# State-space direct term: scaled by ScalarE from the transposed norm and transposed back into the output bank, in place of split products with a diagonal

**Profile.** How to read it: one execution, slowest core, us unless ns; L and a number is a source line. 1 busy time by engine, 2 the same in 40 slices (tenths; PEclk the granted TensorE clock), 3 DMA queues, 4 the chain that set the end, 5 groups by cost and what they waited for, 6 DMA issues and landing times.

```text
span 563.4 us, 9232 instructions
## 1 busy us (share of the span) xinstructions
PE 525.9 (93%) x3004; PEld 378.2 (67%) x3004; DVE 385.5 (68%) x614; ACT 298.6 (53%) x508; POOL 161.6 (29%) x348
## 2 busy tenths in 40 slices
PE   3678999999999999999998899899999979999996
PEld 3366555455654566545643588698988968898986
DVE  2367777767779776777776446977778896646443
ACT  1222667657567665677677545345424743354442
POOL 3026573301003000474831045405142163031200
PEclk9989999789999999999999999999999989999999
DMA  8964446523344432444202320000000000101011
GB/s 209 311 100 67 83 69 124 102 40 52 64 76 68 66 50 47 73 77 77 38 2 76 101 106 1 1 2 0 0 0 1 1 0 2 39 0 37 1 37 38
DMA packets 20898, 31.55 MB, mean 56 GB/s; under 512 B 5440, under 2 KB 11328, under 8 KB 20096
## 3 DMA queue, kind: packets, MB, share of 16 engines
q1 hardware_dynamic: 20864, 31.12, 26.5%
HBM read 11.83 MB, written 2.10 MB: 25 GB/s over the span
## 4 chain that ended last, share of the span: by engine, by line
PE 76%; DVE 11%; ACT 4%; issue 3%; DMA 2%; SPq 1%; POOL 1%; DVEq 0%; ACTq 0%; POOLq 0%
PE bank L1252 50%; PE banks L1252 22%; DVE STK L1076 3%; DMA WRAW<-in_wqkv 2%; PE banks L368 2%; PE bank L1325 1%; DVE XH L361 1%; DVE STAT L343 1%; ACT STK L956 1%; DVE MX L1069 1%; DVE XN L376 1%; ACT PT L887 1%; DVE X L1200 1%; ACT PT L949 1%; SPq L452 1%
## 5 line engine op out<-in xcount | busy, mean ns | idle before, releaser
L1252 PE MATMUL bank<-STK 128*128 128x256 f32 (+1 forms) x1024 | 214.4, 325 | 5.1 <-ACT PT L887 2.8
L1252 PEld LDWEIGHTS bank<-STK 128*128 128x128 f32 (+1 forms) x1024 | 146.5, 191 | 71.1 <-ACT PT L887 49.6
L887 ACT ACTIVATE PT<-bank 128x512 f32<-128x512 f32 x256 | 148.1, 596 | 64.8 <-PE bank L1252 55.4
L1069 DVE TENSOR_REDUCE MX<-banks 128x2 f32<-128x1024 f32 x128 | 154.9, 1218 | 32.7 <-PE banks L1252 32.0
L1252 PE MATMUL banks<-XN,STK 128*128 128x512 f32 x384 | 101.6, 403 | 0.7 <-ACT STK L956 0.4
L1076 DVE TENSOR_TENSOR STK<-PT,STK 128x512 fp32r<-128x512 f32 (+1 forms) x68 | 57.1, 843 | 63.3 <-ACT STK L956 63.2
L949 ACT ACTIVATE PT<-banks,VEC_SB 128x512 f32<-128x512 f32 x64 | 44.1, 689 | 98.7 <-PE banks L1252 96.6
L1252 PE MATMUL banks<-STK 65*128 65x512 f32 x256 | 83.1, 407 | 2.6 <-DMA STK<-SRCK 2.0
L1252 PEld LDWEIGHTS banks<-XN,STK 128*128 128x128 f32 x384 | 69.2, 191 | 16.9 <-ACT STK L956 3.9
L1252 PE MATMUL bank<-PT,AO 128*32 128x512 f32 x512 | 69.9, 619 | 0.0
L1252 PEld LDWEIGHTS banks<-STK 65*128 65x128 f32 x256 | 49.1, 195 | 9.8 <-issue 2.3
(11 more groups left out here) (128 smaller groups left out, 538.5 us busy)
## 6 DMA issues: line engine op xcount, KB each, us to landing
STK<-SRCQ SPq DMA_DIRECT2D x128, 64.0 KB, 2.3
STK<-SRCK SPq DMA_DIRECT2D x128, 64.0 KB, 2.3
PT<-in_wmod SPq DMA_DIRECT2D x1, 2560.0 KB, 13.9
X<-in_x SPq DMA_DIRECT2D x4, 512.0 KB, 13.8
WRAW<-in_w SPq DMA_DIRECT2D x2, 1024.0 KB, 4.9
PT<-in_w SPq DMA_DIRECT2D x2, 1024.0 KB, 7.7
out_y<-X SPq DMA_DIRECT2D x8, 256.0 KB, 2.1
WRAW<-in_wqkv SPq DMA_DIRECT2D x1, 768.0 KB, 10.2
```

Source lines behind the costliest of these rows:

```text
L887: a.activation(PTV[:, kt, j, :], bank[4 + j % 2], ACT.Exp, scale=SCALE).then_inc(exp_done, 1)
L1069: v.reduce_max(MX[:, (s // 4) % 2, s % 4, 2 * half:2 * half + 2], PS1[:, 2 * half:2 * half + 2, :], AX_X).then_inc(s1_free, 1)
L1252: return nc.tensor.matmul(out_, lhsT, rhs, start=start, stop=stop, skip_group_check=True)
```

**Old kernel.**

- median of 3 runs: 563.9 us (563.49 to 572.67)
- span of the profiled execution: 563.4 us
- PE busy: 525.9 us (93%)
- DVE busy: 385.5 us (68%)
- ACT busy: 298.6 us (53%)
- POOL busy: 161.6 us (29%)
- chain that ended last: PE 76%, DVE 11%, ACT 4%

**Task.**

```python
def _s5(u, Lam_re, Lam_im, B_re, B_im, C_re, C_im, D_diag, log_step):
    ...
    _, xs = jax.lax.associative_scan(binop, (A, Bu), axis=1)
    Cc = C_re + 1j * C_im
    return 2.0 * jnp.einsum('blp,dp->bld', xs, Cc).real + D_diag * u

y_mod = _ln(y) * (1 + scale_a[:, None]) + shift_a[:, None]
a_y = _s5(y_mod, Lam_re, Lam_im, B_re, B_im, C_re, C_im, D_diag, log_step)
y = y + gate_a[:, None] * a_y
```

**Change tried.** The diagonal and its two split parts go. ScalarE makes SKIP = (norm * scale + shift) * D * gate at `ft` 2 straight from the banks of the transposed norm, by a scale and a bias that GpSimd computes once (SKIP_AB). At the outputs TensorE transposes SKIP back into the output bank (8 transposes a frame), and the gated products are added on top. SKIP takes two stretches of AO, in part those of the diagonal.

```diff
--- before.py
+++ after.py
@@ -166,6 +166,7 @@
         ONE_S = sb("ONE_S", [P, KT, B])
         AB = sb("AB", [P, 4, 2, KT, B])
         DG = sb("DG", [P, KT, B])
+        SKIP_AB = sb("SKIP_AB", [P, 2, KT, B])
         STAT = sb("STAT", [P, TT, 6])
         MV = sb("MV", [P, TT, 2])
         VE = sb("VE", [P, TT])
@@ -208,11 +209,10 @@
         BB = AO[:, 3072:3584].rearrange("p (m n) -> p m n", m=2)
         WC = AO[:, 3584:4096].rearrange("p (m n) -> p m n", m=2)
         WGF = AO[:, 4096:4608].rearrange("p (m n) -> p m n", m=2)
-        DGF = AO[:, 4608:4864].rearrange("p (k n) -> p k n", k=KT)
         BBT = AO[:, 5120:5632].rearrange("p (m n) -> p m n", m=4)
         WB = WQ[:, 0:1024].rearrange("p (s m n) -> p s m n", s=2, m=4)
         WG = WQ[:, 1024:2048].rearrange("p (s m n) -> p s m n", s=2, m=2)
-        DGP = WQ[:, 2048:2560].rearrange("p (s k n) -> p s k n", s=2, k=KT)
+        SKIP = AO[:, 4096:6144].rearrange("p (k a t) -> p k a t", k=KT, a=2)[:, :, 1, :]
 
         PS = [ctx.enter_context(nc.psum_tensor(f"bank{i}", [P, 512], F32)) for i in range(4, 8)]
         PS1 = ctx.enter_context(nc.psum_tensor("banks0_3", [P, 4, 512], F32))
@@ -286,7 +286,7 @@
         s5_tables, s5_inputs = sem("s5_tables"), sem("s5_inputs")
         s5 = {n: sem(f"{n}_s5") for n in
               ("t_full", "xnf", "xn_hi", "xn_ready", "bu_full", "t1", "t2", "rot", "scan", "cyf", "cy_hi", "cy_lo",
-               "wgf", "wg_hi", "wg_lo", "out_full", "out_free", "bb_t", "bbt", "wb_hi", "wb_lo")}
+               "wgf", "wg_hi", "wg_lo", "skip", "out_full", "out_free", "bb_t", "bbt", "wb_hi", "wb_lo")}
 
 
         MT_FIRST = 4
@@ -721,9 +721,11 @@
 
                 pool.wait_ge(mt_ready, len(MT_PARTS))
                 link(affine(1, M_SCALE1, M_SHIFT1, "ln2_w", "ln2_b"))
-                g.tensor_scalar(AB[:, 2, 0, :, :], mt(M_SCALE2), 1.0, None, ALU.add)
                 g.tensor_copy(AB[:, 2, 1, :, :], mt(M_SHIFT2))
-                g.tensor_tensor(DG[:, :, :], mt(M_GATE_A), over_b("d_diag"), ALU.mult)
+                link(g.tensor_scalar(AB[:, 2, 0, :, :], mt(M_SCALE2), 1.0, None, ALU.add))
+                link(g.tensor_tensor(DG[:, :, :], mt(M_GATE_A), over_b("d_diag"), ALU.mult))
+                g.tensor_tensor(SKIP_AB[:, 0, :, :], AB[:, 2, 0, :, :], DG[:, :, :], ALU.mult)
+                g.tensor_tensor(SKIP_AB[:, 1, :, :], mt(M_SHIFT2), DG[:, :, :], ALU.mult)
                 link(g.tensor_scalar(ONE_S[:, :, :], mt(M_SCALEF), 1.0, None, ALU.add))
                 link(g.tensor_scalar(AB[:, 3, 0, :, :], mt(M_SCALEC), 1.0, None, ALU.add))
                 link(g.tensor_tensor(AB[:, 3, 0, :, :], AB[:, 3, 0, :, :], ONE_S[:, :, :], ALU.mult))
@@ -789,9 +791,6 @@
                 for i in range(2):
                     g.tensor_tensor(WGF[:, i, :], WC[:, i, :],
                                     GATE_A[:, bass.ds(j, 1), :].rearrange("p a n -> p (a n)"),
-                                    ALU.mult).then_inc(s5["wgf"], 1)
-                for k in range(KT):
-                    g.tensor_tensor(DGF[:, k, :], IDENT[:, :], DG[:, k, bass.ds(j, 1)].to_broadcast([P, P]),
                                     ALU.mult).then_inc(s5["wgf"], 1)
 
             def output_bias(f, layer):
@@ -963,10 +962,13 @@
                             act.wait_ge(s5["t_full"], 2 * j + (k + 1))
                             a.activation(XNF2[:, k, :], bank[T_BANK + k], ACT.Identity, bias=ab(2, 1, k, j),
                                          scale=ab(2, 0, k, j)).then_inc(s5["xnf"], 1)
+                        for k in range(KT):
+                            a.activation(SKIP[:, k, :], bank[T_BANK + k], ACT.Identity,
+                                         bias=SKIP_AB[:, 1, k, bass.ds(j, 1)],
+                                         scale=SKIP_AB[:, 0, k, bass.ds(j, 1)]).then_inc(s5["skip"], 1)
                     if with_s5 and ft == 3:
-                        act.wait_ge(s5["wgf"], 4 * j + 4)
+                        act.wait_ge(s5["wgf"], 2 * j + 2)
                         a.activation(WG[:, 0, :, :], WGF[:, :, :], ACT.Copy).then_inc(s5["wg_hi"], 1)
-                        a.activation(DGP[:, 0, :, :], DGF[:, :, :], ACT.Copy).then_inc(s5["wg_hi"], 1)
                     if with_s5 and ft == 5:
                         for m in range(2):
                             act.wait_ge(s5["cyf"], 2 * j + (m + 1))
@@ -1169,9 +1171,8 @@
                     v.tensor_tensor(T1, bank[S5_BANK], TAB_C, ALU.mult).then_inc(s5["t1"], 1)
                     dve.wait_ge(s5["bu_full"], 2 * j + 2)
                     v.tensor_tensor(T2, bank[S5_BANK + 1], TAB_S, ALU.mult).then_inc(s5["t2"], 1)
-                    dve.wait_ge(s5["wg_hi"], 2 * j + 2)
+                    dve.wait_ge(s5["wg_hi"], j + 1)
                     lo_of(WG[:, 1, :, :], WGF[:, :, :], WG[:, 0, :, :]).then_inc(s5["wg_lo"], 1)
-                    lo_of(DGP[:, 1, :, :], DGF[:, :, :], DGP[:, 0, :, :]).then_inc(s5["wg_lo"], 1)
                 if ft == 5:
 
                     dve.wait_ge(s5["rot"], j + 1)
@@ -1496,17 +1497,17 @@
 
             def s5_outputs_pe(j):
 
-                pe.wait_ge(s5["wg_lo"], 2 * j + 2)
+                pe.wait_ge(s5["wg_lo"], j + 1)
                 pe.wait_ge(s5["cy_lo"], 2 * j + 2)
                 for tt in range(TT):
                     at, into = slice(tt * P, (tt + 1) * P), bank[S5_BANK + tt // 2]
                     c0 = D * (tt % 2)
-                    parts(into[:, c0:c0 + D], [(lambda p, m=m: CYP[:, m, p, at], lambda q, m=m: WG[:, q, m, :])
-                                               for m in range(2)], stop=False)
                     for k in range(KT):
-                        op = parts(into[:, c0 + k * P:c0 + (k + 1) * P],
-                                   [(lambda p: XN2[:, k, p, at], lambda q: DGP[:, q, k, :])],
-                                   start=False, stop=k == KT - 1)
+                        nc.tensor.matmul(into[:, c0 + k * P:c0 + (k + 1) * P], SKIP[:, k, at], IDENT[:, :],
+                                         start=tt % 2 == 0 and k == 0, stop=False, is_transpose=True,
+                                         skip_group_check=True)
+                    op = parts(into[:, c0:c0 + D], [(lambda p, m=m: CYP[:, m, p, at], lambda q, m=m: WG[:, q, m, :])
+                                                    for m in range(2)], start=False)
                     if tt % 2 == 1:
                         op.then_inc(s5["out_full"], 1)
 
@@ -1526,6 +1527,8 @@
                     if with_s5 and ft == 2:
                         transpose_norm(norm_s5(f), s5["t_full"])
                     if with_next and ft == 5:
+                        if with_s5:
+                            pe.wait_ge(s5["skip"], 2 * f)
                         transpose_norm(norm_next(f, with_s5), ffn["t_full"])
                 down(f, layer, FT - 2)
                 down(f, layer, FT - 1)
```

**Outcome.** The kernel now needs 0.63% less time.

The changed kernel takes 561.7 us (median of 20 runs) against 565.2 us for the kernel before (20 runs). The ratio is 0.9937, with a 95% interval of 0.991 to 0.9965: about 3.5 us less, faster by more than the noise and by less than 2%.

The account below looks back on a forecast made before the run. The prediction took TensorE's work to bound the state-space frames, except at frame starts, where it waits for VectorE. Savings of 0.7 + 0.7 + 1.0 + 1.7 + 0.3 = 4.4 us gave 559.5 us, between 556.3 and 562.7.

Parts of the forecast that it names:

- TensorE's own saving: In the four state-space frames TensorE loses 24 matmuls and gains 8 transposes: 1.7 us a frame, 6.9 us over four.
- GpSimd and VectorE shut each other out at the frame starts: At the next frame's start VectorE's first low part stretches to 1.64 us beside GpSimd's bias add, ending 0.56 us after it.
- 0.7 us at the starts of frames 2 and 3: Between frames 1 and 2, and 2 and 3: 0.7 us saved each, GpSimd's chain moving forward only by the diagonal's 0.76 us.
- 1.0 us in frame 4, for the diagonal: In frame 4 TensorE waits 2.27 us for XH behind GpSimd: 1.0 us saved for the diagonal alone, nothing from the outputs.
- 1.7 us after frame 4: After frame 4 no such wait stands, so TensorE's whole saving of 1.7 us counts.
- 0.3 us at frame 1: At frame 1's start the change saves perhaps 0.3 us.
- ScalarE's added passes cost nothing: ScalarE gets about 1.1 us more a frame, off the path, as TensorE wants the tile behind it several microseconds later.
- A clock that drops for longer in frame 4: Shorter outputs only lengthen TensorE's frame 4 wait, dropping its clock longer; ScalarE's passes delay low parts: about 566 us.

**Why the forecast of about 4.4 us came out at 3.9 us in the stretch and 3.5 us in the time.**

**The main cause.** The change takes 1.77 us of work from TensorE in each of four frames, 7.1 us in all, and brings 3.9 us in the stretch of these frames and 3.5 us in the time, because three of the four following frames start behind other engines. In two of them GpSimd's output bias add of 2.4 us keeps VectorE from the first low part of the frame. With this add moved out of the way, in a kernel with the change and in one without, the change was worth 5.35 us in the stretch where it acts (an estimated 6.4 us with one dip of the clock put back), instead of 3.90 us, and 2.11 and 1.81 us in the two stages instead of 0.71 and 0.73 us. In the third, the first frame of the second layer, next to nothing came of the 1.77 us: 0.14 us, and 0.08 us with the add moved.

In the time the forecast was 559.5 us, between 556.3 and 562.7 us, and 561.7 us was measured. Of the 2.2 us between them 1.2 us are the kernel before, which took 565.15 us over 20 runs and not the 563.9 us of three, and 1.0 us is the saving.

**TensorE's own saving: right.** The forecast was 24 products less 8 transposes, 1.7 us a frame. The outputs went from 5.50 to 3.73 us in every frame, that is by 1.77 us. The transposes into a bank that matmuls then add to cost about 0.1 us each, as the norm's transposes do.

**GpSimd and VectorE shut each other out at the frame starts: right.** The forecast read this from one low part that took 1.64 us beside the bias add. With the change the low part came 1.1 us earlier relative to the add (0.2 instead of 1.3 us after its start) and took 2.72 us, ending again about 0.55 us after the add. With the add elsewhere it took 0.69 us, and TensorE's wait of 1.08 us was gone. The Trainium skill ("SBUF — State Buffer", section "Who interferes with whom") says of the pair of ports that VectorE and GpSimd share that whoever issues first has it "for the whole instruction; the other **fully blocks**", and that a `tensor_tensor` with both inputs in SBUF contends with GpSimd's reads. These numbers agree: the low part reads two SBUF tiles, and the add reads X.

**0.7 us at the starts of frames 2 and 3: the size right (0.71 and 0.73 us), its reason only half.** The forecast said that the start moves by what the diagonal's multiplication takes from GpSimd's chain, 0.76 us. Between these two kernels it did: counted from the previous transposes the add began 0.70 us earlier in both frames, and the low part ended 0.55 us after it as before. But the saving does not hang on this multiplication. With this multiplication put back into the changed kernel the two stages lost only 0.04 and 0.09 us. With it taken out of the kernel before they gained only 0.38 and 0.31 us. What happens depends on the order of arrival. The low part and the rows XH, 0.7 and 1.4 us of VectorE, have to pass around one add of 2.4 us, and TensorE's `down` of 1.43 us follows the low part, the transposes both `down` and XH. When the add comes first, it holds the low part and `down` waits 1.08 us. When the low part comes first, the add holds XH and the transposes wait 1.11 us. Both orders end at nearly the same time. The forecast took the first order as given, and that it stayed so was partly luck.

**1.0 us in frame 4, for the diagonal: wrong, it was 0.15 us.** This is the term that was mis-sized. That the shorter outputs give nothing here was right: `down` starts 20.24 us after the last transposes of frame 3 in the kernel before and 20.23 us in the changed one, and also in both kernels with the bias add moved. At this change of layers VectorE makes the low parts of the new layer's second weights, and `down` needs them. Its row goes from the low parts of the first weights over the residual and the statistics to those of the second weights, and the last output bank is done before it gets there. In both kernels `down` starts 0.10 us after the last of these low parts, that of the first hidden tile, although the profile names nothing that it waited for (`issue`). So the whole 1.77 us of TensorE turned into a wait of 2.54 us instead of 0.77 us. What was missed is the order again. The diagonal did leave GpSimd's chain, and counted from the previous transposes the bias add ended 0.81 us earlier. But, starting earlier, it held the second of the four XH operations instead of the fourth, and two more had to follow, in 0.65 us. The timelines of VectorE and GpSimd, before and then changed:

```profile
453.65 4.06 DVE L361 TENSOR_SCALAR XH<-X,MV,RSTD 128x256 f32<-128x256 f32 x4
...
455.22 2.34 POOL L806 TENSOR_TENSOR X<-X,AO 128x1024 f32<-128x1024 f32 x1
```

```profile
453.91 3.91 DVE L361 TENSOR_SCALAR XH<-X,MV,RSTD 128x256 f32<-128x256 f32 x4
454.65 2.37 POOL L805 TENSOR_TENSOR X<-X,AO 128x1024 f32<-128x1024 f32 x1
```

The add ends at 457.56 us before, and XH 0.15 us later; changed, the add ends at 457.02 us and XH 0.80 us later, so XH gained only 0.16 us. From the start of `down` to the transposes it is 3.94 and 3.80 us, and 1.50 us where the add was moved away.

**1.7 us after frame 4: right, and 0.3 us short.** The stage got 2.00 us shorter: 1.77 us from the outputs and 0.2 us from a wait in front of a later `down` that shrank from 0.81 to 0.60 us. No state-space work lies in the next frame, and its bias add comes later.

**0.3 us at frame 1: the size right by luck.** The stage gained 0.32 us, as the difference of a loss and a gain that were not forecast. Without the diagonal in front the bias add fell in among the four XH operations, which took 4.09 instead of 2.23 us, so that the transposes waited 2.94 instead of 1.08 us and came 1.85 us later in the stage. Then two later waits, of 0.31 and 1.46 us, were gone, and from these transposes to the next ones it took 12.30 instead of 14.47 us.

**ScalarE's added passes cost nothing: right.** From the transposes that feed them to the next ones it is 12.05 us before and 12.06 us changed in frame 2, and 12.07 and 12.06 us in frame 3.

In sum the stages gave 0.32 + 0.71 + 0.73 + 0.14 + 2.00 = 3.90 us. The total came near the forecast of 4.4 us since 0.3 us too little after frame 4 made up for part of the 0.9 us too much in frame 4.

**A clock that drops for longer in frame 4, the strongest way to the other side: it happened, and cost nothing.** In the kernel before the granted clock was still full during `down` and fell with the transposes; in the changed one it was 0.56 from `down` on, for about twice as long. The table by stretch, before and then changed:

```profile
453.70:457.70 4.00, 1.67 (x12) 1.49 (x12) 4.00 (x6) 1.27 (x2) 3.78 (x4) 1.00 0.00 0
457.70:461.70 4.00, 3.94 (x15) 3.42 (x16) 3.93 (x14) 1.55 (x2) 1.50 (x2) 0.57 0.00 0
```

```profile
454.00:457.90 3.90, 2.57 (x13) 2.31 (x13) 3.90 (x5) 1.27 (x2) 2.95 (x2) 0.56 0.02 4
457.90:461.80 3.90, 3.90 (x14) 3.44 (x15) 3.83 (x13) 2.69 (x4) 1.48 (x2) 0.56 0.00 0
```

The added part of the drop made `down` last 2.55 instead of 1.67 us, but TensorE had to wait for XH behind it anyway. The rest was there before: from the transposes to the next ones the frame took 13.71 us before and 13.72 us changed. So the forecast's fear of a longer drop was right, and its price was not.

What stays open is what decides whether the clock drops in frame 4. It did in the kernel before, the changed one and the changed one with the diagonal kept on GpSimd. It did not where the diagonal was made once, after waits of nearly the same length as in the kernel before, nor in the changed kernel with the add moved, where `down` had waited the same 2.54 us as in the changed one. One trace of each kernel cannot say whether this belongs to a kernel or to an execution.

**What to carry to other kernels.**

Before counting a saving on the busiest engine, look at what its next wait would be: here each of three frame starts hung on an operation of another engine that had hardly any slack, and of 1.77 us a frame 0.7 us or next to nothing arrived. Where VectorE and GpSimd work on SBUF at the same moment, draw the order in which their operations arrive rather than adding up one engine's chain, because taking an operation out may only change which of the others is held. If such an add is needed late, as a residual's bias is, try it where the other engine has slack, and look at what it meets there: moved, it made the changed kernel 0.9825 of the kernel before (interval 0.9751 to 0.9899) instead of 0.9937, though TensorE then waited 2.25 us for low parts that the add met elsewhere.

**What the runs showed of the hardware.**

- Among several VectorE operations in a row, GpSimd gets in between single instructions. At the change of layers three low parts, two of 128x1024 and one of 128x512 (the row shows the first form), took 4.02 us beside GpSimd's two products, which took 3.15 us where they take 1.43 us in other frames. One by one the low parts took 1.22, 1.76 and 1.21 us, and each product started while a low part was running and ended while the next was:

```profile
449.96 4.02 DVE L1078 TENSOR_TENSOR STK<-PT,STK 128x1024 fp32r<-128x1024 f32 x3
450.29 3.15 POOL L792 TENSOR_TENSOR AO<-AO,GATE_A 128x256 f32<-128x256 f32 x2
```

- Two float32 transposes of 128x128 and the six float32r matmuls of 256 columns behind them, into one bank, kept a pace of 0.93 us. The six matmuls alone took 0.76 us at the most before (411.21 to 411.97), so passing between the two kinds showed no cost beyond the transposes' own 0.1 us each.
- TensorE's granted clock fell to 0.56 or 0.57, as a mean over stretches of 4 us, in frame 4, which is near its lower level of 1.2 GHz. In the kernel before it fell at the transposes, after waits of 0.77 and 2.27 us; in the changed one already in `down`, after one wait of 2.54 us. Around it the changed kernel had the full clock:

```profile
450.00:454.00 4.00, 1.54 (x6) 0.92 (x6) 4.00 (x5) 1.18 (x2) 4.00 (x4) 1.00 0.00 0
461.80:471.60 9.80, 9.80 (x62) 8.81 (x60) 5.59 (x11) 4.50 (x8) 3.96 (x4) 1.00 0.00 0
```

From these transposes to the next it is 13.71 and 13.72 us with the drop, 12.22 us without it where the diagonal was made once, and 12.06 us where the bias add was moved. So the drop cost 1.5 to 1.7 us, an estimate from these four. What of it fell into the `down` ahead of the transposes was free.
- The time of one kernel went with the mean granted clock of the execution: the changed one took 555.9 us at 0.993 and 561.7 us at 0.978. A difference of 3.5 us can therefore not be read from two spans; it takes many runs, or the stretch in which the change acts.
